# Shared-expert sums of the last two token groups kept in SBUF and added in PSUM, with five shared units after the routed experts

## The chip, the cores and the metric

The kernel runs on one core of a Trainium2 chip. The metric is the device time of one execution in microseconds (us), lower is better. Engines are named as the profile names them: PE (TensorE matmul), PEld (TensorE weight load), DVE (VectorE), ACT (ScalarE), POOL (GpSimd) and SP (SyncE, which here only issues DMAs). Times within the trace are counted from the start of the span.

## What is computed

A block on x of shape (8, 256, 128): a state-space layer with its modulation, and then the mixture of experts that this change is about.

```python
h = _layernorm(x) * (1 + cb) + sb                 # 2048 tokens of 128
sh = gelu(einsum('td,sdh->sth', h, sW1) + sb1)    # 2 shared experts, hidden size 512
shared = (einsum('sth,shd->std', sh, sW2) + sb2).mean(axis=0)
gates = h @ rW + rb                               # 8 experts, the top 2 of each token
w = softmax weights of the two chosen gates
y = einsum('eth,ehd->etd', gelu(einsum('td,edh->eth', h, W1) + b1), W2) + b2
out = x + gb * (shared + sum over the two chosen experts of w * y)
```

## The kernel before

**Shared part.** The 2048 tokens form 4 groups of 512. In a group there are 8 units, one for each of 2 shared experts and each quarter of the hidden size; a unit is an `up` (three matmuls of 512 columns into psU0 or psU1), a gelu on ACT and a `down` (a float32 matmul that adds to psY or psA). A job is a run of units that sums in one bank. There are five: groups 0, 1 and 2 whole, then group 3 in two jobs, the second of which holds the last `BEHIND` = 7 of the 32 units. Units before `BEFORE` = 25 run ahead of the routed experts, the others behind them. ACT takes a finished job out of PSUM into `yT` (`shared_out`, L560). PE turns it to tokens by rows in psT1 (`shared_back`, L1166), and DVE multiplies it by the gate gb and adds it to x2 (`shared_base`, L898 and L905). `yT` has one buffer and psT1 one, so `shared_back(j)` waits for `shared_base(j - 1)` (`base_done`). The bias of the routed experts enters through a matmul on each group's closing unit (L1142), from `shareT`, which DVE copies in `shares_turned`.

**Routed part.** DVE chooses experts and places in four parts of 512 tokens. POOL sends each token's row twice to a table in DRAM with 32 indirect DMAs (`dispatch`, L432), in order of the parts, with the small `ratio` steps (L422), which the weights need, in between. DVE works out the table of tiles in two phases (`tiles(0)`, `tiles(1)`). SP waits for the second, closes the eight regions with a DMA each (L324), waits for the rows of parts 0 to 2 and then fetches tiles of 128 rows (L332). DVE also makes the low halves of the routed first-layer weights (`weights_low`, L910), once ACT has made the high halves.

Then 39 steps follow. In each PE turns one tile's rows (L1240), does the first layer of the one before (L1254 to L1256) and the second layer of the tile two before that (L1268). DVE copies weights and rows for PE, ACT does gelu and the weighted result, and POOL scatters the result to DRAM (L487).

**End.** PE does the late units while the last scatters land and SP reads the results back in eight pieces of 256 tokens (L354). `sum_piece` adds a token's two expert rows in PSUM by identity matmuls: two of 256 columns in a piece (L1300). Pieces 6 and 7 (group 3) also take the late job's part from `yT`, in three matmuls for each 128 tokens (L1305, L1307). DVE multiplies a piece by gb (`gated`, L1044) and adds x2 (`finished`, L1049), and ACT issues its store (L637).

The order on each engine is the order of the code; engines meet by semaphores alone.

Of the kernel before, what the change touches and what calls it, by code (L numbers as in the profile page):

```python
# [40 lines left out]
BEHIND = HC + 3  # L41
# [29 lines left out]
SUMS = 4  # L71
# [27 lines left out]
def program(nc, x, first, wmod, params, consts, rb, w1, w2, b2, out):  # L99
# [3 lines left out]
    with ExitStack() as ctx:  # L103
# [53 lines left out]
        hs, yT = sb("hs", [P, 4, H]), sb("yT", [P, GT * P])  # L157
# [21 lines left out]
        pieceS = [psT2, psV, psA, psG]  # L179
# [72 lines left out]

        def left_behind(lag, end):

            return [j for j, (_, _, last) in enumerate(JOBS[:-2]) if last - 1 + lag >= end]
# [102 lines left out]
        def _(pool):  # L358
# [109 lines left out]
            dispatch(1, range(0, 2))  # L468
            ratio(3)
            dispatch(1, range(2, QT))  # L470
# [30 lines left out]
        def _(act):  # L501
# [50 lines left out]
            def shared_out(j):  # L552

                group, first, end = JOBS[j]
                act.wait_ge(down_done, end)
                act.wait_ge(rw_done, 1)
                if j >= 1:
                    act.wait_ge(yt_done, j)
                if first % UNITS_G == 0:
                    s.activation(yT[:], sharedY[j % 2][:], ACT.Identity, bias=sb2[:, 0:1], scale=1.0 / NS).then_inc(yT_done, 1)  # L560
                else:
                    s.activation(yT[:], sharedY[j % 2][:], ACT.Copy, scale=1.0 / NS).then_inc(yT_done, 1)
# [34 lines left out]
            for j in left_behind(OUT_LAG, BEFORE) + [len(JOBS) - 2]:  # L597
                shared_out(j)
# [34 lines left out]
            shared_out(len(JOBS) - 1)  # L633
# [6 lines left out]
        def _(dve):  # L640
# [339 lines left out]
            weights(PARTS - 1)  # L980
            split_shares(3)
# [4 lines left out]
            shared_base(0)  # L986
# [3 lines left out]
            for u in range(UNITS_G + BACK_LAG, BEFORE + 2):  # L990
                if (j := job_behind(u, BACK_LAG)) is not None:
                    shared_base(j)
            for j in left_behind(BACK_LAG, BEFORE + 2):
                shared_base(j)
# [47 lines left out]
            def gated(n):  # L1042
                dve.wait_ge(summed_done, n + 1)
                tt(mix[:, PIECES[n], :], pieceS[n % SUMS][:, 0:SEQ].rearrange("p (j d) -> p j d", d=D),  # L1044
                   mtab[:, n:n + 1, 3, :].to_broadcast([P, TB, D]), ALU.mult).then_inc(mixed_done, 1)
# [4 lines left out]

            for n in range(len(PIECES) + 1):
                if n < len(PIECES):
                    gated(n)
                if n >= 1:
                    finished(n - 1)

        @block.tensor
        def _(pe):
# [102 lines left out]
            def shared_back(j):  # L1161
                pe.wait_ge(yT_done, j + 1)
                if j >= 1:
                    pe.wait_ge(base_done, j)
                for t in range(GT):
                    last = tr(psT1[:, P * t:P * t + P], yT[:, P * t:P * t + P], c_("ident"))  # L1166
                last.then_inc(yt_done, 1)

            def unit(u, first, end):
# [5 lines left out]
                if (j := job_behind(u, BACK_LAG)) is not None and JOBS[j][1] >= first:  # L1175
                    shared_back(j)
# [53 lines left out]
            for j in left_behind(BACK_LAG, BEFORE + 2):  # L1230
                shared_back(j)
# [11 lines left out]
            def first_layer(t, k):  # L1243
# [3 lines left out]
                if isinstance(t, int) and t + k == 2:  # L1247
                    pe.wait_ge(base_done, len(JOBS) - 1)
# [32 lines left out]
            shared_back(len(JOBS) - 2)  # L1281
# [9 lines left out]
            def sum_piece(n):  # L1291
                pe.wait_ge(s_back[n], 16)
                if n >= SUMS:
                    pe.wait_ge(mixed_done, n + 1 - SUMS)
                behind = n >= 2 * JOBS[-1][0]
                if behind:
                    pe.wait_ge(yT_done, len(JOBS))
                if not behind:
                    for choice in range(TOPK):
                        last = mm(pieceS[n % SUMS][:, 0:SEQ], c_("ident"), back[:, PIECES[n], choice, :], start=choice == 0,  # L1300
                                  stop=choice == TOPK - 1)
                for j in range(TB if behind else 0):
                    o, i = pieceS[n % SUMS][:, D * j:D * j + D], TB * n + j
                    t = i - GT * JOBS[-1][0]
                    mm(o, yT[:, P * t:P * t + P], c_("ident"), start=True, stop=False)  # L1305
                    for choice in range(TOPK):
                        last = mm(o, c_("ident"), back[:, i, choice, :], start=False, stop=choice == TOPK - 1)  # L1307
                last.then_inc(summed_done, 1)

            for n in range(len(PIECES)):  # L1310
# [38 lines left out]
```

## Time and profile before

| | |
|---|---|
| median of 3 runs | 207.28 us (206.44 to 207.54) |
| the profiled execution, its own time | 207.59 us |
| its span, first to last instruction | 205.7 us |
| PE busy | 168.4 us (82%) |
| DVE, POOL, ACT busy | 142.3, 119.7, 109.9 us |

A row of the chain of waits is a start, a duration and the work that the end of the program hung on at that time; a row of the timeline is one group of instructions, with the idle time before it and what ended that in brackets. An engine named at the end of a row's arrow is the one that was waited for.

### The profile page before, as it was taken

The page shows a single profiled execution, that of the slowest core. Times are in us where ns is not written, and L with a number is a line of the kernel's source. Part 1 is how long each engine was busy: PE and PEld are TensorE (multiplying, and loading weights), DVE is VectorE, ACT ScalarE, POOL GpSimd, SP SyncE. Part 2 cuts the span into 40 slices and gives each one's busy share as a digit, 9 for nine tenths or more (in the row PEclk, how much of TensorE's full clock was granted, in tenths as well). Part 3 has the DMA queues.
Part 4 walks back from the last instruction along what each step waited for, and adds up shares of the span by engine and source line. Part 5 has one row for each costly group of instructions (what it writes and reads, how often), then busy time and mean ns, then how long its engine had stood idle before and what let it go on. Part 6 is the DMA issues. An engine that isn't in the chain of part 4 may idle for free.

```text
span 205.7 us, 5098 instructions
## 1 busy us (share of the span) xinstructions
PE 168.4 (82%) x1360; PEld 124.4 (60%) x1360; DVE 142.3 (69%) x602; ACT 109.9 (53%) x297; POOL 119.7 (58%) x166
## 2 busy tenths in 40 slices
PE   0541767759969699997696699999999999989993
PEld 0221555535545335443343599999999999964592
DVE  2999999999896833889643976776676667510073
ACT  2191313454625334477242588888888888864300
POOL 3535458775267883778775047777777777771000
PEclk9999999996999979999699999999999999999998
DMA  6938994001003021011351123222222222000953
GB/s 193 339 135 266 343 396 142 25 27 32 25 5 97 31 79 42 26 52 52 94 131 62 31 65 82 77 77 77 77 71 72 63 67 64 28 20 9 299 193 114
DMA packets 22528, 20.99 MB, mean 102 GB/s; under 512 B 3112, under 2 KB 17756, under 8 KB 22514
## 3 DMA queue, kind: packets, MB, share of 16 engines
q1 hardware_dynamic: 17568, 14.76, 23.7%
q0 software_dynamic: 2272, 4.24, 6.2%
q10 hardware_dynamic: 2674, 1.83, 2.8%
q8 instruction: 6, 0.10, 0.2%
q14 instruction: 8, 0.07, 0.1%
HBM read 13.87 MB, written 6.35 MB: 98 GB/s over the span
## 4 chain that ended last, share of the span: by engine, by line
PE 55%; DVE 31%; issue 5%; POOL 3%; ACT 2%; DMA 1%; DVEq 1%; POOLq 0%
PE psY L1268 9%; PE psG L1268 9%; PE psY L1145 7%; DVE h L804 2%; PE psA L1145 2%; PE psU L1126 2%; DVE xh L798 2%; PE psU L1256 2%; PE psU L1255 2%; PE psU L1254 2%; PE psU L1128 2%; PE psU L1127 2%; DVE pq L776 2%; DVE stats L677 2%; DMA fst<-in_first 1%
## 5 line engine op out<-in xcount | busy, mean ns | idle before, releaser
L487 POOL DMA_INDIRECT expert_results<-pq,to_row x39 | 39.1, 1002 | 21.6 <-issue 11.4
L432 POOL DMA_INDIRECT expert_rows<-rows,pos x32 | 33.4, 1044 | 10.5 <-issue 8.7
L549 ACT ACTIVATE hs<-psU,par 128x512 f32<-128x512 f32 x32 | 21.9, 687 | 24.9 <-PE psU L1128 24.9
L609 ACT ACTIVATE hs<-psU,b_now 128x128 f32<-128x128 f32 x80 | 22.8, 368 | 7.9 <-PE psU L1256 7.7
L1145 PE MATMUL psY<-hs,w_raw 128*128 128x512 f32 x46 | 24.6, 623 | 0.0
L1013 DVE COPY gs<-w1hl 128x1024 f16 x39 | 16.5, 424 | 9.3 <-issue 8.5
L1268 PE MATMUL psY<-gd,hs 128*128 128x128 f32 x160 | 22.2, 281 | 0.0
L1087 PE MATMUL psA<-CTga,gd 128*128 128x128 f32 x64 | 13.0, 366 | 10.6 <-POOL gd L397 8.9
L1268 PE MATMUL psG<-gd,hs 128*128 128x128 f32 x152 | 21.0, 281 | 0.0
L1022 DVE COPY gd<-w_raw 128x512 f32 x39 | 19.0, 486 | 2.0 <-PE psG L1268 1.0
L1268 PEld LDWEIGHTS psY<-gd,hs 128*128 128x128 f32 x160 | 19.4, 192 | 0.0
L1087 PEld LDWEIGHTS psA<-CTga,gd 128*128 128x128 f32 x64 | 11.0, 260 | 12.8 <-POOL gd L397 11.8
L1268 PEld LDWEIGHTS psG<-gd,hs 128*128 128x128 f32 x152 | 18.5, 192 | 0.0
L1254 PE MATMUL psU<-xgT,gs 128*128 128x128 f16 x80 | 14.4, 219 | 0.7 <-DVE xgT L1005 0.7
L1255 PE MATMUL psU<-xgT,gs 128*128 128x128 f16 x80 | 14.4, 219 | 0.0
L1256 PE MATMUL psU<-xgT,gs 128*128 128x128 f16 x80 | 14.4, 219 | 0.0
L1078 PE MATMUL psV<-h1T,par 128*128 128x256 f32 x16 | 8.3, 619 | 6.6 <-DVE pq L776 5.9
L1126 PE MATMUL psU<-h2T,sw1h 128*128 128x512 f16 x32 | 13.1, 409 | 0.6 <-issue 0.5
L609 ACT ACTIVATE hs<-psT,b_now 128x128 f32<-128x128 f32 x40 | 11.4, 368 | 3.6 <-PE psT L1256 3.6
L1127 PE MATMUL psU<-h2T,sw1h 128*128 128x512 f16 x32 | 12.9, 403 | 0.0
L1128 PE MATMUL psU<-h2T,sw1l 128*128 128x512 f16 x32 | 12.9, 402 | 0.0
L480 POOL COPY to_row<-tags 128x1 int32 (+1 forms) x39 | 10.2, 261 | 3.8 <-DVE tags L1007 3.6
(239 smaller groups left out, 449.3 us busy)
## 6 DMA issues: line engine op xcount, KB each, us to landing
w_raw<-in_w SPq DMA_DIRECT2D x20, 256.0 KB, 6.7
xg<-expert_rows SPq DMA_DIRECT2D x39, 65.0 KB, 1.8
mtab<-modulation SPq DMA_DIRECT2D x8, 256.0 KB, 4.6
w_raw<-expert_results SPq DMA_DIRECT2D x8, 256.0 KB, 4.7
x_sb<-in_x SPq DMA_DIRECT2D x4, 256.0 KB, 5.4
rows<-rows SPq DMA_DIRECT2D x8, 128.0 KB, 2.2
out<-w_raw ACTq DMA_DIRECT2D x8, 128.0 KB, 1.9
expert_results<-pq,to_row POOLq DMA_INDIRECT x39
```

The costliest lines, as they stand in the source:

```text
L432: g.indirect_dma_start(rows_dram, bass.IndirectOffsetOnAxis(ap=pos[:, n:n + 1], axis=0), rows[:, i, k, :], None).then_inc(s_sent[q >= EARL ...
L487: g.indirect_dma_start(back_dram, bass.IndirectOffsetOnAxis(ap=to_row[:, n:n + 1], axis=0), yg[:, n, :], None, bounds_check=T * TOPK - 1, ...
L549: s.activation(hs[:, u % 4, :], sharedU[u % 2][:], ACT.Gelu, bias=p_("b1")[:, r:r + 1], scale=1.0 / WSCALE).then_inc(act_done, 1)
L609: last = s.activation(hs[:, n, ch * P:ch * P + P], routedU[n][:, ch * P:ch * P + P], ACT.Gelu, bias=b1_now[:, n, ch:ch + 1], scale=1.0 / W ...
L1022: v.tensor_copy(w2_now[:, n % 2, :], w2_raw[:, bass.ds(e + NS, 1), :]).then_inc(r_second, 1)
L1087: last = mm(psA[:, D * j:D * j + D], gd[:, b % 2, k, P * j:P * j + P], CTga[:, b % 3, :], start=k == 0, stop=k == 1)
L1126: mm(o, sw1h[:, hid], h2T[:, 0, tok], start=True, stop=False)
L1145: mm(sharedY[j % 2][:], w2_raw[:, e, ch * P:ch * P + P], hs[:, u % 4, :], start=u == JOBS[j][1] and q is None, stop=u == JOBS[j][2] - 1).t ...
L1254: mm(o, high, xgT[:, n, 0, :], start=True, stop=False)
L1255: mm(o, high, xgT[:, n, 1, :], start=False, stop=False)
L1256: last = mm(o, low, xgT[:, n, 0, :], start=False, stop=True)
L1268: last = mm(o, hs[:, n, c128], w2_now[:, n % 2, c128], start=ch == 0, stop=ch == HC - 1)
```

## The change

`BEHIND` becomes 5, so that 27 units stand ahead of the routed experts and 5 behind. `yT` gets two buffers. Only groups 0 and 1 (`BACKS` = 2) still go through `shared_back` and `shared_base`; of groups 2 and 3 `yT` keeps the sums, and the late job is added to group 3's by one DVE instruction. At the end `shared_piece` opens the bank of each of the pieces 4 to 7 with a matmul that gives zeros and adds the shared part by two matmuls of 128 columns; `sum_piece` then adds the expert rows with two of 256 columns for every piece. Each of the eight pieces has a bank of its own. On DVE `shared_base(0)` moves ahead of `split_shares(3)` and `tiles(1)`. On POOL the rest of part 1 moves ahead of `ratio(3)`.

```diff
-BEHIND = HC + 3
+BEHIND = HC + 1
+BACKS = NG - 2
...
-        hs, yT = sb("hs", [P, 4, H]), sb("yT", [P, GT * P])
+        hs, yT = sb("hs", [P, 4, H]), sb("yT", [P, 2, GT * P])
...
-        pieceS = [psT2, psV, psA, psG]
+        pieceS = [psT2, psV, psA, psG, psT1, psU0, psU1, psY]
...
-            dispatch(1, range(0, 2))
+            dispatch(1, range(QT))
             ratio(3)
-            dispatch(1, range(2, QT))
             for q in range(2, PARTS):
                 dispatch(q, range(QT))
...
-                if j >= 1:
-                    act.wait_ge(yt_done, j)
...
+                if j >= 2:
+                    act.wait_ge(yt_done, j - 1)
+                s.activation(yT[:, j % 2, :], sharedY[j % 2][:], ACT.Identity, bias=sb2[:, 0:1], scale=1.0 / NS).then_inc(yT_done, 1)
...
             for u in range(BEFORE, UNITS):
                 gelu(u)
-            shared_out(len(JOBS) - 1)
...
             weights(PARTS - 1)
+            shared_base(0)
             split_shares(3)
             tiles(1)
             shares_turned(2)
             for e in range(NE // 2):
                 weights_low(e)
-            shared_base(0)
             for e in range(NE // 2, NE):
                 weights_low(e)
             shares_turned(3)
             for u in range(UNITS_G + BACK_LAG, BEFORE + 2):
-                if (j := job_behind(u, BACK_LAG)) is not None:
+                if (j := job_behind(u, BACK_LAG)) is not None and j < BACKS:
                     shared_base(j)
-            for j in left_behind(BACK_LAG, BEFORE + 2):
-                shared_base(j)
...
-                if isinstance(t, int) and t + k == 0:
-                    shared_base(len(JOBS) - 2)
...
+            dve.wait_ge(down_done, UNITS)
+            dve.wait_ge(yT_done, len(JOBS) - 1)
+            stt(yT[:, 1, :], sharedY[0][:], 1.0 / NS, yT[:, 1, :], ALU.mult, ALU.add).then_inc(yT_done, 1)
             for n in range(len(PIECES) + 1):
...
-            for j in left_behind(BACK_LAG, BEFORE + 2):
-                shared_back(j)
...
             turn_rows(0, 0)
-            shared_back(len(JOBS) - 2)
+            pe.wait_ge(yT_done, len(JOBS) - 1)
             tile_steps(pe, routed)
...
+            def shared_piece(n):
+                mm(pieceS[n][:, 0:SEQ], ones_b[:], lower16[:, 0:1].to_broadcast([P, SEQ]), start=True, stop=False, skip_group_check=True)
+                for j in range(TB):
+                    t = TB * n + j - GT * (n // 2)
+                    mm(pieceS[n][:, D * j:D * j + D], yT[:, n // 2 % 2, P * t:P * t + P], c_("ident"), start=False, stop=False,
+                       skip_group_check=True)
+            def sum_piece(n):
+                behind = n >= 2 * BACKS
+                pe.wait_ge(s_back[n], 16)
+                for choice in range(TOPK):
+                    last = mm(pieceS[n][:, 0:SEQ], c_("ident"), back[:, PIECES[n], choice, :], start=choice == 0 and not behind,
+                              stop=choice == TOPK - 1, skip_group_check=True)
+                last.then_inc(summed_done, 1)
+
+            shared_piece(2 * BACKS)
             for u in range(BEFORE, UNITS + 2):
                 unit(u, BEFORE, UNITS)
+            shared_piece(2 * BACKS + 1)
+            sum_piece(0)
+            sum_piece(1)
+            pe.wait_ge(yT_done, len(JOBS))
+            shared_piece(2 * BACKS + 2)
+            shared_piece(2 * BACKS + 3)
+            for n in range(2, len(PIECES)):
+                sum_piece(n)
```

PE at the hand-over from the shared units to the routed steps, before: the last two units close (L1142, L1145), groups 2 and 3 are turned (L1166), and the first tiles' rows are turned between and behind them (L1240).

```order
L1128 MATMUL psU0<-h2T,sw1l 128x512
L1145 MATMUL psY<-hs,w2_raw 128x512
L1142 MATMUL psY<-shareT,b2s 128x512
L1145 MATMUL psY<-hs,w2_raw 128x512
L1142 MATMUL psA<-shareT,b2s 128x512
L1145 MATMUL psA<-hs,w2_raw 128x512
L1166 MATMUL psT1<-cst,yT 128x128 x4
L1240 MATMUL psT2<-ident16,xg 128x128 x2
L1166 MATMUL psT1<-cst,yT 128x128 x4
L1240 MATMUL psA<-ident16,xg 128x128 x2
L1254 MATMUL psU0<-xgT,gs 128x128
```

The same place now (L1115 to L1117 are the `up`, L1134 the `down`, L1227 the turned rows):

```order
L1117 MATMUL psU1<-h2T,sw1l 128x512
L1131 MATMUL psY<-shareT,b2s 128x512
L1134 MATMUL psY<-hs,w2_raw 128x512
L1115 MATMUL psU0<-h2T,sw1h 128x512
L1116 MATMUL psU0<-h2T,sw1h 128x512
L1117 MATMUL psU0<-h2T,sw1l 128x512
L1134 MATMUL psA<-hs,w2_raw 128x512 x2
L1131 MATMUL psA<-shareT,b2s 128x512
L1134 MATMUL psA<-hs,w2_raw 128x512
L1227 MATMUL psT2<-ident16,xg 128x128 x2
L1227 MATMUL psA<-ident16,xg 128x128 x2
L1241 MATMUL psU0<-xgT,gs 128x128
```

Two more units stand ahead of the first tile, and both turns of yT are gone from there.

DVE between the second table of tiles and the first routed step, before: the table's last cast (L879), the low halves (L910), and the group sums (L898, L905).

```order
L879 CAST tile_i<-tile_f 1x24
L944 COPY shareT<-psT 48x512
L910 SCALAR_TENSOR_TENSOR w1hl<-w_raw,w1hl 128x512 x4
L898 TENSOR_TENSOR sh<-psT,mtab 128x256 x2
L905 TENSOR_TENSOR x<-x,sh 128x512
L910 SCALAR_TENSOR_TENSOR w1hl<-w_raw,w1hl 128x512 x4
L944 COPY shareT<-psT 48x512
L898 TENSOR_TENSOR sh<-psT,mtab 128x256 x2
L905 TENSOR_TENSOR x<-x,sh 128x512
L898 TENSOR_TENSOR sh<-psT,mtab 128x256 x2
L905 TENSOR_TENSOR x<-x,sh 128x512
L278 TENSOR_LOAD expert_i
```

DVE now, first ahead of the second table (which begins with `end_f`), then behind it:

```order
L882 TENSOR_TENSOR rows<-rows,wgt 128x4
L888 TENSOR_TENSOR sh<-psT,mtab 128x256 x2
L895 TENSOR_TENSOR x<-x,sh 128x512
L927 TENSOR_TENSOR share<-pick,rows 128x64
L929 CAST share<-share 128x4x2x16
L930 TENSOR_TENSOR share<-share 128x4x16
L844 TENSOR_TENSOR end_f<-cnt,cst 1x8
```

```order
L869 CAST tile_i<-tile_f 1x24
L934 COPY shareT<-psT 48x512
L900 SCALAR_TENSOR_TENSOR w1hl<-w_raw,w1hl 128x512 x8
L934 COPY shareT<-psT 48x512
L888 TENSOR_TENSOR sh<-psT,mtab 128x256 x2
L895 TENSOR_TENSOR x<-x,sh 128x512
L274 TENSOR_LOAD expert_i
```

Group 0's sum moved ahead of the table; two of the four sums (with the one inside the first routed step) are gone.

PE behind its last unit, before (L1300 one piece; L1305 and L1307 half a piece):

```order
L1145 MATMUL psY<-hs,w2_raw 128x512 x3
L1300 MATMUL psT2<-w1_raw,cst 128x256 x2
L1300 MATMUL psV<-w1_raw,cst 128x256 x2
...
L1300 MATMUL psV<-w1_raw,cst 128x256 x2
L1305 MATMUL psA<-cst,yT 128x128
L1307 MATMUL psA<-w1_raw,cst 128x128 x2
L1305 MATMUL psA<-cst,yT 128x128
```

And now (L1277 the zeros, L1280 the shared part, L1287 the expert rows):

```order
L1134 MATMUL psY<-hs,w2_raw 128x512 x3
L1277 MATMUL psU0<-lower16,ones_b 128x256
L1280 MATMUL psU0<-cst,yT 128x128 x2
L1287 MATMUL psT2<-w1_raw,cst 128x256 x2
L1287 MATMUL psV<-w1_raw,cst 128x256 x2
L1277 MATMUL psU1<-lower16,ones_b 128x256
L1280 MATMUL psU1<-cst,yT 128x128 x2
L1277 MATMUL psY<-lower16,ones_b 128x256
L1280 MATMUL psY<-cst,yT 128x128 x2
L1287 MATMUL psA<-w1_raw,cst 128x256 x2
```

The shared part of four pieces stands among the first sums instead of inside the last two.

## Rows read from the trace of the kernel before

**Rows 1.** Chain of waits, whole program: start us, duration us, what.

```profile
103.13 0.32 PE psU L1126
...
109.45 1.06 PE psA L1145 x2
...
117.91 0.95 PE psY L1268 x8
...
178.40 0.95 PE psG L1268 x8
```

**Rows 2.** Timeline of PE around the hand-over: start, duration, work, idle before.

```profile
99.27 1.08 PE L1166 MATMUL psT<-cst,yT 128*128 128x128 f32 x4 [2.62 <-DVE x L905]
...
112.61 0.63 PE L1166 MATMUL psT<-cst,yT 128*128 128x128 f32 x4 [1.56 <-DVE x L905]
...
113.81 0.23 PE L1254 MATMUL psU<-xgT,gs 128*128 128x128 f16 x1 [0.46 <-DVE xgT L1005]
...
115.00 0.23 PE L1254 MATMUL psU<-xgT,gs 128*128 128x128 f16 x1 [0.23 <-DVE xgT L1005]
...
117.06 0.23 PE L1254 MATMUL psT<-xgT,gs 128*128 128x128 f16 x1 [1.11 <-DVE xgT L1005]
```

**Rows 3.** One stretch: PE, PEld, DVE, ACT, POOL busy, granted clock, DMA share, GB/s.

```profile
99.20:102.80 3.60, 3.53 (x10) 1.90 (x11) 1.78 (x3) 1.13 (x2) 2.68 (x4) 0.59 0.35 105
```

**Rows 4.** Timeline of DVE, second table of tiles and group 0's sum.

```profile
91.09 0.15 DVE L854 TENSOR_TENSOR end_f<-cnt,cst 1x8 f32<-1x8 f32 x1
...
97.66 0.74 DVE L898 TENSOR_TENSOR sh<-psT,mtab 128x256 f32<-128x256 f32 x2
...
99.04 1.94 DVE L910 SCALAR_TENSOR_TENSOR w1hl<-w_raw,w1hl 128x512 f16<-128x512 f32 x3
```

**Rows 5.** Timeline of SP: the DMA issues of its queue.

```profile
96.00 8.50 SPq L324 DMA_DIRECT2D expert_rows<-empty  x8
105.03 12.54 SPq L332 DMA_DIRECT2D xg<-expert_rows  x7
```

**Rows 6.** DMA issues from 92 to 120 us: size, median us to landing.

```profile
xg<-expert_rows SPq DMA_DIRECT2D x9, 65.0 KB, 2.1
```

**Rows 7.** Timeline of ACT: group 3's sum leaves PSUM.

```profile
111.06 0.69 ACT L560 ACTIVATE yT<-psA,sb 128x512 f32<-128x512 f32 x1 [1.21 <-PE psT L1166]
```

**Rows 8.** Timeline of POOL: `ratio(3)`, and a scatter beside the low halves.

```profile
83.03 1.04 POOL L422 TENSOR_TENSOR wgt<-euler,wgt 128x4 f32<-128x4 f32 x1 [3.92 <-DVE wgt L884]
...
95.71 2.86 POOL L432 DMA_INDIRECT expert_rows<-rows,pos  x1 [0.30 <-issue]
98.87 1.08 POOL L432 DMA_INDIRECT expert_rows<-rows,pos  x1 [0.30 <-issue]
```

**Rows 9.** Chain of waits at the end: late units and sums.

```profile
185.69 0.86 PE psY L1145 x2
187.19 0.86 PE psY L1145 x2
...
194.29 0.86 PE psT L1300 x4
...
199.69 0.45 PE psA L1307 x4
```

**Rows 10.** First and last of the eight read-backs: size, us to landing.

```profile
w_raw<-expert_results SPq DMA_DIRECT2D x1, 256.0 KB, 2.9
...
w_raw<-expert_results SPq DMA_DIRECT2D x1, 256.0 KB, 5.4
```

**Rows 11.** Timeline of the end: issues of the read-backs and of the stores.

```profile
188.89 3.97 SPq L354 DMA_DIRECT2D w_raw<-expert_results  x8
...
196.84 7.03 ACTq L637 DMA_DIRECT2D out<-w_raw  x8
```

**Rows 12.** Half a microsecond of the read-back, columns as in rows 3.

```profile
195.50:196.00 0.50, 0.50 (x4) 0.45 (x3) 0.11 (x1) 0.00 (x0) 0.00 (x0) 1.00 1.08 377
```

**Rows 13.** The page's costliest groups: busy us, mean ns, idle before, its releaser.

```profile
L487 POOL DMA_INDIRECT expert_results<-pq,to_row x39 | 39.1, 1002 | 21.6 <-issue 11.4
```

More of the change, by code:

```diff
@@ L70 @@
 PIECES = [slice(TB * b, TB * b + TB) for b in range(BATCH)]
-SUMS = 4
 ROUNDS = SEQ.bit_length() - 1
@@ L251, in program @@
         OUT_LAG, BACK_LAG = 2, 5
-        def left_behind(lag, end):
-            return [j for j, (_, _, last) in enumerate(JOBS[:-2]) if last - 1 + lag >= end]
         def uses(t, k):
@@ L556, in shared_out @@
                 act.wait_ge(rw_done, 1)
-                if j >= 1:
-                    act.wait_ge(yt_done, j)
[L559 to L562, printed above, removed]
+                if j >= 2:
+                    act.wait_ge(yt_done, j - 1)
+                s.activation(yT[:, j % 2, :], sharedY[j % 2][:], ACT.Identity, bias=sb2[:, 0:1], scale=1.0 / NS).then_inc(yT_done, 1)
             act.wait_ge(mods_done, 1)
@@ L596, in _ @@
                     shared_out(j)
-            for j in left_behind(OUT_LAG, BEFORE) + [len(JOBS) - 2]:
-                shared_out(j)
+            shared_out(len(JOBS) - 2)
             def routed_gelu(t, k):
@@ L1043, in gated @@
                 dve.wait_ge(summed_done, n + 1)
-                tt(mix[:, PIECES[n], :], pieceS[n % SUMS][:, 0:SEQ].rearrange("p (j d) -> p j d", d=D),
+                tt(mix[:, PIECES[n], :], pieceS[n][:, 0:SEQ].rearrange("p (j d) -> p j d", d=D),
                    mtab[:, n:n + 1, 3, :].to_broadcast([P, TB, D]), ALU.mult).then_inc(mixed_done, 1)
@@ L1165, in shared_back @@
                 for t in range(GT):
-                    last = tr(psT1[:, P * t:P * t + P], yT[:, P * t:P * t + P], c_("ident"))
+                    last = tr(psT1[:, P * t:P * t + P], yT[:, j, P * t:P * t + P], c_("ident"))
                 last.then_inc(yt_done, 1)
@@ L1174, in unit @@
                     down(u - 2)
-                if (j := job_behind(u, BACK_LAG)) is not None and JOBS[j][1] >= first:
+                if first == 0 and (j := job_behind(u, BACK_LAG)) is not None and j < BACKS:
                     shared_back(j)
@@ L1247, in first_layer @@
                 if isinstance(t, int) and t + k == 2:
-                    pe.wait_ge(base_done, len(JOBS) - 1)
+                    pe.wait_ge(base_done, BACKS)
                 if from_tile(t, k, UNROLL):
@@ L1286, in _ @@
             pe.wait_ge(r_y, TILES)
+            def shared_piece(n):
[12 more added lines that the diff above has]
+            shared_piece(2 * BACKS)
             for u in range(BEFORE, UNITS + 2):
                 unit(u, BEFORE, UNITS)
[L1291 to L1310, printed above, removed]
+            shared_piece(2 * BACKS + 1)
[5 more added lines that the diff above has]
+            for n in range(2, len(PIECES)):
                 sum_piece(n)
```

## The prediction

> **What bounds the kernel now.** I read the chain of waits first, from its end backwards. From 117.91 to 178.40 us it is PE alone, one second layer of the routed experts after another [rows 1]: 35 steps, (178.40 - 117.91) / 35 = 1.728 us each. The change does not touch what PE does in a step. So it has to be judged by when these steps begin and by what follows the last of them.
>
> Ahead of the steps I read PE's timeline for its idle time and who ended it. PE stood for 2.62 us until 99.27 [rows 2], because group 1's sum was to be turned into psT1 and DVE had group 0's sum still to take out; that sum stood behind the second table of tiles and four low halves, from 97.66 to 99.04 [rows 4]. After the pause the granted clock was 0.59 on average in the stretch from 99.20 to 102.80 [rows 3], near the lower of the two levels (1.2 of 2.4 GHz), and the work there took almost twice as long. Later PE waited 1.56 us for group 2's sum, and 1.11 us in the third routed step, where DVE did group 3's sum before the tile's rows [rows 2].
>
> Behind the steps PE has seven late units and eight sums, with no wait for the read-back. Up to 79 us, where POOL comes to part 1, the two kernels do the same.
>
> **The change part by part.**
>
> *The pause and the clock.* On DVE group 0's sum now runs at about 91 us, ahead of the table (`end_f`, 91.09) [rows 4], and its input in psT1 has been there since before. So PE's pause goes: it could have gone on at 99.27 - 2.62 = 96.65. The work from 99.27 to the next unit at 103.13 [rows 1, 2] took 3.86 us; at full clock it is 3.86 x 0.59 = 2.28. Unit 22 then starts at 96.65 + 2.28 = 98.93, which is 4.2 us earlier.
>
> *Two more units ahead.* A unit is 187.19 - 185.69 = 1.50 us [rows 9], so two are 3.0 us of PE, on its path. ACT's gelu and its two takes out of PSUM fit in the same time. The last `down` ended at 109.45 + 1.06 = 110.51 [rows 1]; now at 110.51 - 4.2 + 3.0 = 109.3.
>
> *The hand-over.* The turns of groups 2 and 3 and their sums on DVE go. PE turns the first tile's rows at once and then waits for ACT to take group 3's sum out of psA, which is the bank of the second tile's rows: 0.69 us [rows 7], until 110.0. DVE copies the first tile's rows under this wait, and does nothing else then. The second tile's rows take about 0.3 (half of the 0.63 of four larger turns [rows 2]), so the first layer starts at 110.3 instead of 113.81: 3.5 earlier. The second first layer came 115.00 - 113.81 = 1.19 later, the third 2.06 after that with group 3's sum in between [rows 2]. Without this sum I take 1.19 twice: the third is at 112.7 instead of 117.06, **4.4 us earlier**, and the even steps with it. Ends: 3.5, if the third step keeps its old distance, and 4.9, if it costs 0.7, about what three dozen matmuls and turns need when DVE is ready.
>
> *What lies beside it.* The table of tiles ends later by group 0's sum, 99.04 - 97.66 = 1.38 us [rows 4]. SP is queued behind it: eight closing DMAs from 96.00 and the first fetch at 105.03 [rows 5], so 106.4 now, and landed 2.1 later [rows 6] at 108.5. PE asks for it at 109.3. This costs nothing, with 0.8 us of cover; without cover it would cost what it is late. The shares' copy, right behind the table on DVE, also moves by 1.38. SP's first closing DMA went out on the finished table at 96.00 [rows 5], so the copy is done by about 97.8 now; PE wants it just before unit 22, at about 98.6. POOL no longer stands 3.92 us for `ratio(3)` [rows 8] in the middle of part 1, and its scatters end earlier. POOL is not on the chain there and the first fetch waits for SP, so I count 0; both ends are 0 as long as the rows of parts 0 to 2 land before 106.4, which the earlier scatters make safer. The 1.04 us of `ratio(3)` come later for DVE, by about one microsecond, and DVE asks for them only near 90 us.
>
> *The end.* Two units fewer: -3.0. Pieces 6 and 7 took six matmuls of 128 columns each, and two such take 0.45 [rows 9]: 1.34 for a piece; now they take 0.86 like the rest, 2 x (0.86 - 1.34) = -1.0. New are four shared pieces, each with two of these matmuls (0.45) and the zeros. A bfloat16 matmul of 256 columns next to float32 ones isn't in the trace: the three 16-bit ones of an `up` take 1.50 - 0.86 = 0.64 for 3 x 512 columns [rows 9], so 0.11; the float32 ones of 256 columns take 0.43, so the bounds are 0 and 0.43, and I take 0.11 since the 16-bit row is nearest. 4 x 0.56 = 2.24 (1.8 to 3.5). The addition of the late job on DVE, of the size of ACT's 0.69, lies under the first two sums. ACT's old copy of it lay beside PE too. **The end is 3.0 + 1.0 - 2.2 = 1.8 us shorter** (0.5 to 2.2).
>
> The read-back must keep up. The eight loads are issued from 188.89 and the last at about 192.4 [rows 11]; the first landed after 2.9 us, at 191.8, and the last after 5.4, at 197.8 [rows 10]. On the same clock PE's first sum now wants piece 0 at 194.29 - 3.0 + 2 x 0.56 = 192.4, and the last sum wants piece 7 at about 199.5. The cover is 0.6 us at first and 1.7 at the end.
>
> **Sum:** 4.4 + 1.8 = 6.2 us off the profiled execution's 207.59 (span 205.7), or 201.4. The median of the runs is 0.31 lower, and from it the time is 201.1.
>
> **Rivals.**
>
> *SP sets the hand-over.* The way from table to first rows is serial, and it is now 1.38 us longer with 0.8 us to spare. If the eight closing DMAs take a third longer than 8.50 [rows 5], rows land 2.8 later and PE is 2.0 later: 203.1. For it: everything else in that place got shorter. Against it: nothing in the way itself is new.
>
> *The stores run into the read-backs.* The first store was issued at 196.84 [rows 11], 2.6 us after the first sum began at 194.29, when the last loads were landing. It now comes near 195.0 on that clock, and loads at that time already fill the DMA engines (share 1.08, 377 GB/s [rows 12]). A store is 128 KB for each 0.86 us, 150 GB/s, so the loads would go at some 227, the 2.8 us that they still need from 195.0 become 2.8 x 377 / 227 = 4.6, and the last piece lands 1.8 later with a cover of 1.7. If the mixture also moves less in all, at most the end's gain goes: 202.9. The Trainium skill ("DMA: Bandwidth & Descriptors", Issuing engines are not separate DMA queues) says that DMAs of all queues run on the same 16 engines and interleave. By that rule this sharing happens whichever engine issues the stores; no run here has yet shown the two together.
>
> *Slower.* The steps get longer. Beside four low halves on DVE one scatter took 2.86 us [rows 8] where its neighbours take about 1. In a routed step POOL's scatter takes 1.0 and POOL idles 21.6 / 39 = 0.55 us before it [rows 13], and DVE copies weights all along. Should the earlier start set DVE's copies on the scatters' time so that each loses over 0.55, POOL becomes the bound; 0.19 us more, 39 times, is 7.4, and the time 208.5. It decides from a loss of 0.74 a scatter, or a step of 1.92. Against it: the engines meet in every step by the same semaphores, and 35 steps were even. The Trainium skill ("SBUF — State Buffer", Who interferes with whom) says that DVE and GpSimd share a port pair as an exclusive lock. By that rule the long scatter is a blocked one; the next one, beside three low halves, took only 1.08 [rows 8], so the trace agrees in part.
>
> *The clock doesn't come back.* If PE stands elsewhere before 103 us, say for the shares' copy, the 3.86 - 2.28 = 1.6 us aren't saved: 202.7.
>
> **How the numbers follow.** Forecast 0.68; SP 0.11; stores 0.12; clock 0.06; slower steps 0.03. The forecast's own bounds (3.5 to 4.9 and 0.5 to 2.2) give 200.2 to 203.3, and SP, clock and stores lie in that; the runs before reached 0.8 us below their median, and I take half of that off the lower end: 199.8 to 203.2 holds 8 in 10. About 0.5% (1.0 us) is what a measurement can tell from no change. All cases but the last are faster by more; for combinations of them I leave 0.02 to no change and 0.95 to faster.
>
> **What would show it.** In the changed kernel's trace: no wait of PE near 97 and a clock of 1.00 there; unit 22 near 98.9; first layer near 110.3 and second layers from about 113.5, then 1.728 us a step; the first fetch issued near 106.4 and no PE wait for it; late units and sums on PE without a break, the last sum about 17.6 us after the last second layer. It is wrong if PE waits for fetched rows, if sums wait for read-backs, or if a step is over 1.75.

## The result, and the profile after

The changed kernel takes **198.91 us** at the median of four runs (198.49 to 201.0), against 207.09 for the kernel before beside it; the ratio is 0.9627, with a 95% interval of 0.9555 to 0.9700. The forecast was 201.1, with 199.8 as its low end: the sign was right, and the gain was larger than the range allowed. The profiled execution of the kernel before, 207.59 us, counts as a slow one, since it is over 1.5% above the fastest run of that kernel (204.2), and such runs are left out of the ratios and intervals here, but not out of the medians.

From the page of the changed kernel, its span, the busy times and the granted clock in 40 slices of the span:

```profile
span 197.0 us, 5077 instructions
...
PE 164.0 (83%) x1356; PEld 122.6 (62%) x1356; DVE 140.4 (71%) x597; ACT 108.9 (55%) x296; POOL 124.6 (63%) x166
...
PEclk9999997579996999999999999999999999999998
```

The same clock row of the kernel before:

```profile
PEclk9999999996999979999699999999999999999998
```

Before, the clock is low in three places: slice 10, slice 15 (72 to 77 us; a slice is 205.7 / 40 = 5.14 us) and slice 20 (98 to 103 us, behind the pause that the change removes). After, the slices around 98 us have a 9. But the stretch from 72 to 77 us has a 9 too, and slices 7 to 9 and 13 (59 to 64 us; a slice is 4.93 us) are low instead, **where both kernels do the same work**.

PE's timeline of the changed kernel shows the hand-over (columns as in [rows 2]):

```profile
85.57 0.18 PE L1178 MATMUL psV<-lower,ones_b 128*128 128x40 bf16 x1
...
96.89 0.39 PE L1115 MATMUL psU<-h2T,sw1h 128*128 128x512 f16 x1
...
107.17 0.28 PE L1227 MATMUL psT<-ident,xg 128*128 128x128 f16 x2
108.12 0.29 PE L1227 MATMUL psA<-ident,xg 128*128 128x128 f16 x2 [0.67 <-ACT yT L554]
108.24 0.22 PE L1241 MATMUL psU<-xgT,gs 128*128 128x128 f16 x1
...
109.24 0.23 PE L1241 MATMUL psU<-xgT,gs 128*128 128x128 f16 x1
...
110.03 0.22 PE L1241 MATMUL psT<-xgT,gs 128*128 128x128 f16 x1
...
110.70 1.11 PE L1255 MATMUL psY<-gd,hs 128*128 128x128 f32 x8
```

Unit 22 (96.89) has no wait ahead of it; the only wait at the hand-over is the 0.67 us for group 3's sum. The three first layers come 1.00 and 0.79 us after one another, where [rows 2] had 1.19 and 2.06.

The chain of waits of the changed kernel (columns as in [rows 1]):

```profile
110.87 0.95 PE psY L1255 x8
...
171.36 0.95 PE psG L1255 x8
...
175.78 0.38 ACT pq L610
176.29 0.27 PE psT L1277
...
185.40 0.87 PE psT L1287 x4
...
192.56 0.88 PE psY L1287 x4
```

The 35 steps are (171.36 - 110.87) / 35 = 1.728 us, as before [rows 1]. The last sum ends at 192.56 + 0.88 = 193.44, which is 17.7 us after the last second layer, at whose end ACT begins (175.78). (For one and the same group the chain's start lies up to 0.2 us behind the timeline's; the table below goes by the timeline.)

To see where the time came from, both traces are cut at two places that both kernels have: the first matmul of the fourth `rank` (85.57 above), behind which lies all that the change moves on PE, and the first second layer of the routed experts (110.70 above). `rank` is what PE adds up, once for each of the four parts, to find the places of the tokens. In the kernel before, PE's timeline has at the second and the fourth `rank`, at unit 22 and at the first second layer

```profile
69.23 0.19 PE L1192 MATMUL psV<-picked,lower 128*128 128x32 bf16 x1 [1.88 <-DVE picked L827]
...
87.55 0.18 PE L1189 MATMUL psV<-lower,ones_b 128*128 128x40 bf16 x1
...
103.06 0.39 PE L1126 MATMUL psU<-h2T,sw1h 128*128 128x512 f16 x1
...
117.74 1.11 PE L1268 MATMUL psY<-gd,hs 128*128 128x128 f32 x8
```

In us of the span, one profiled execution each:

| | before | changed | earlier or shorter by | forecast |
|---|---|---|---|---|
| fourth `rank` starts | 87.55 | 85.57 | 1.98 | 0 |
| from there to the first second layer | 30.19 | 25.13 | 5.06 | 4.4 (3.5 to 4.9) |
| from there to the end | 87.96 | 86.30 | 1.66 | 1.8 (0.5 to 2.2) |
| span | 205.7 | 197.0 | 8.7 | 6.2 |

So 2 of the 8.7 us lie in code that the change leaves alone. The experiments had to settle what they are, and whether the other two rows have the parts that the forecast gave them. A second pair of executions, b_again and a_again below, gives 0.25, 5.24 and 1.71 in these rows, 7.2 in all: the later two rows come again, the first does not.

### The profile page after: what moved, and what is told of

It reads as the page before. It is cut to its first block, busy times and chain, and to the rows that moved or that the text cites. A ratio compares the mean times of both kernels' runs of the same rounds, so it can differ in the third digit from the quotient of the medians.

```text
span 197.0 us, 5077 instructions
## 1 busy us (share of the span) xinstructions
PE 164.0 (83%) x1356; PEld 122.6 (62%) x1356; DVE 140.4 (71%) x597; ACT 108.9 (55%) x296; POOL 124.6 (63%) x166
## 4 chain that ended last, share of the span: by engine, by line
PE 63%; DVE 24%; issue 4%; POOL 4%; ACT 2%; DMA 1%; DVEq 0%; POOLq 0%
PE psY L1255 10%; PE psG L1255 9%; PE psY L1134 7%; PE psA L1134 5%; PE psU L1115 3%; DVE h L794 3%; PE psU L1117 3%; PE psU L1116 3%; PE psU L1241 2%; PE psU L1242 2%; PE psU L1243 2%; DVE xh L788 2%; DVE pq L766 2%; POOL expert_rows L428 2%; DVE stats L667 2%
## 5 line engine op out<-in xcount | busy, mean ns | idle before, releaser
L482 POOL DMA_INDIRECT expert_results<-pq,to_row x39 | 38.6, 991 | 17.7 <-issue 11.2
L428 POOL DMA_INDIRECT expert_rows<-rows,pos x32 | 37.4, 1170 | 10.5 <-issue 9.0
L1001 DVE COPY gs<-w1hl 128x1024 f16 x39 | 17.4, 447 | 11.6 <-issue 11.4
L1076 PE MATMUL psA<-CTga,gd 128*128 128x128 f32 x64 | 12.5, 355 | 12.5 <-POOL gd L393 10.7
L1134 PE MATMUL psY<-hs,w_raw 128*128 128x512 f32 x42 | 21.6, 603 | 0.0
L1067 PE MATMUL psV<-h1T,par 128*128 128x256 f32 x16 | 7.4, 555 | 6.6 <-DVE pq L766 5.9
L1115 PE MATMUL psU<-h2T,sw1h 128*128 128x512 f16 x32 | 12.4, 386 | 0.1
L993 DVE COPY xgT<-psT 128x256 f16<-128x256 f16 x20 | 5.8, 291 | 9.3 <-PE psT L1227 8.5
L1117 PE MATMUL psU<-h2T,sw1l 128*128 128x512 f16 x32 | 12.4, 387 | 0.0
L1116 PE MATMUL psU<-h2T,sw1h 128*128 128x512 f16 x32 | 12.4, 387 | 0.0
```

The source lines that it names most:

```text
L428: g.indirect_dma_start(rows_dram, bass.IndirectOffsetOnAxis(ap=pos[:, n:n + 1], axis=0), rows[:, i, k, :], None).then_inc(s_sent[q >= EARL ...
L482: g.indirect_dma_start(back_dram, bass.IndirectOffsetOnAxis(ap=to_row[:, n:n + 1], axis=0), yg[:, n, :], None, bounds_check=T * TOPK - 1, ...
L1076: last = mm(psA[:, D * j:D * j + D], gd[:, b % 2, k, P * j:P * j + P], CTga[:, b % 3, :], start=k == 0, stop=k == 1)
L1115: mm(o, sw1h[:, hid], h2T[:, 0, tok], start=True, stop=False)
L1134: mm(sharedY[j % 2][:], w2_raw[:, e, ch * P:ch * P + P], hs[:, u % 4, :], start=u == JOBS[j][1] and q is None, stop=u == JOBS[j][2] - 1).t ...
```

## The experiments

Three sets of runs, on three chips; the kernel before ran beside each. "From `rank` on" is the time from the fourth `rank` to the end of the span.

| kernel | median us (runs) | ratio to before, 95% | `rank` at | from `rank` on |
|---|---|---|---|---|
| b_again | 206.31 (12) | 0.9995 (0.9948 to 1.0043) | 85.73 | 118.4 |
| a_again | 199.46 (6) | 0.9692 (0.9655 to 0.9730) | 85.48 | 111.4 |
| b_fill | 206.36 (12) | 1.0031 (1.0002 to 1.0060) | 86.92 | 116.8 |
| a_fill | 200.20 (6) | 0.9732 (0.9692 to 0.9771) | 86.96 | 111.4 |
| a_late_sum | 203.66 (4) | 0.9893 (0.9789 to 0.9996) | 85.50 | 115.8 |
| b_early_sum | 202.22 (4) | 0.9854 (0.9796 to 0.9913) | 86.63 | 114.3 |
| a_seven | 201.95 (4) | 0.9888 (0.9804 to 0.9973) | 86.02 | 113.6 |
| a_pool_old | 200.20 (4) | 0.9779 (0.9713 to 0.9845) | 85.57 | 111.7 |
| a_late_fill | 202.02 (6) | 0.9832 (0.9781 to 0.9884) | 85.69 | 114.0 |
| a_third | 199.21 (6) | 0.9700 (0.9654 to 0.9746) | 85.52 | 111.5 |
| a_swap | 199.92 (6) | 0.9735 (0.9692 to 0.9779) | 86.53 | 111.5 |
| a_best | 198.78 (6) | 0.9670 (0.9627 to 0.9713) | 85.56 | 111.7 |

The kernel before, beside them, had medians of 205.74 (23 runs), 205.17 (7) and 205.91 (11).

**What are the 2 us ahead of `rank`?** The first theory: the place where the clock is low in the common code changes from run to run. The rival: the change itself moves it. b_again is the kernel before, unchanged; a_again the changed kernel, unchanged; b_fill and a_fill put nine matmuls into a bank that is free then, so that PE is busy through the wait of 1.88 us ahead of the second `rank`:

```diff
             for n in range(STEPS):
+                if n == 10:
+                    pe.wait_ge(h1T_done, BATCH)
+                    for _ in range(9):
+                        mm(psT1[:], sw1h[:, 0:P], h2T[:, 0, 0:GT * P], start=True, stop=True)
                 if n in (8, 10, 12):
                     rank((n - 8) // 2)
```

b_again:

> The kernel before, unchanged, for a second trace of its first 80 us. In its trace the granted clock was 0.55 to 0.60 from 71 to 75 us, and the fourth rank matmuls (first row L1189) began at 87.55; in the changed kernel's trace the clock was 1.00 there and the same matmuls began at 85.57, although the two programs are the same up to 79 us. Theory 1 (the place of the low clock varies from run to run, with the same instructions): the row begins anywhere from 85.5 to 87.6 in another run, and the time lies between 205.1 and 207.6. Theory 2 (something of the change sets it): the row begins at 87.5 again, and the time is 206.4 to 207.6.

a_again:

> The changed kernel, unchanged, for a second trace. Theory 1 (the low clock before 80 us varies from run to run): rank row at 85.5 to 87.6, times spread from 198.5 to 201.0, each 2 us later row giving a 2 us longer time. Theory 2 (the change keeps the clock up): row at 85.6, times at 198.5 to 199.0.

b_fill:

> The kernel before, with nine matmuls of 512 columns (0.215 us each, 1.9 us in all, into psT1, whose content nobody reads after them) where PE waited 1.88 us for the second part's picks, ahead of the second rank. Theory 1 (the low clock from 71 to 75 us follows this wait): clock 1.00 there, the fourth rank at 85.6 to 85.9, 1.6 us off the time: 205.5. Theory 2 (the clock is low there for another reason): as before, 206.9 to 207.6, or later by what the matmuls delay.

a_fill:

> The changed kernel with the same nine matmuls ahead of the second rank. Theory 1: they take away the slower runs, so 198.5 to 199.2 in every run, with the clock at 1.00 from 71 to 75 us; if PE has no wait there (0.48 us in the first trace) they cost up to 1.4 us at that place and PE catches up in the waits behind it. Theory 2: no effect on the time or a loss of up to 1.4, 198.9 to 200.3.

The windows of the kernel before, three stretches of the common code (columns as in [rows 3]):

```profile
59.00:64.00 5.00, 5.00 (x39) 2.99 (x38) 4.62 (x22) 2.09 (x5) 2.90 (x4) 1.00 0.14 43
71.00:73.00 2.00, 2.00 (x6) 0.63 (x5) 1.86 (x18) 0.75 (x2) 1.70 (x2) 0.60 0.39 114
73.00:75.00 2.00, 2.00 (x6) 0.48 (x4) 1.03 (x6) 0.48 (x1) 1.78 (x3) 0.55 0.19 56
```

The same windows of b_again, which is the same program:

```profile
59.00:64.00 5.00, 5.00 (x25) 2.60 (x24) 4.62 (x22) 0.87 (x2) 2.90 (x4) 0.66 0.18 55
71.00:73.00 2.00, 2.00 (x8) 0.72 (x6) 1.83 (x19) 0.82 (x2) 1.67 (x3) 1.00 0.45 130
73.00:75.00 2.00, 2.00 (x18) 1.15 (x18) 0.88 (x5) 1.31 (x3) 1.80 (x2) 1.00 0.13 39
```

And b_again on PE's timeline, at the second and the fourth `rank`:

```profile
69.05 0.19 PE L1192 MATMUL psV<-picked,lower 128*128 128x32 bf16 x1 [0.18 <-DVE picked L827]
...
85.73 0.18 PE L1189 MATMUL psV<-lower,ones_b 128*128 128x40 bf16 x1
```

With the low clock at 59 to 64 us PE is still at work when DVE's `picked` is ready: the slow stretch has eaten the wait (0.18 us instead of 1.88) and cost nothing, and from 71 to 75 the clock is 1.00. With full clock at 59 to 64 PE arrives early, stands 1.88 us, and the stretch behind, which is on the path, runs at 0.60 and 0.55: 12 of PE's instructions instead of 26 from 71 to 75. `rank` is 1.8 us apart between these two executions of one program (87.55 and 85.73), and the trace of the changed kernel happens to be of b_again's kind (0.67 at 59 to 64, 1.00 from 71 to 75). The first theory stands. The other traces bear it out: of the twelve in which PE's work up to `rank` is as it was (all but b_fill and a_fill), only the first, on which the sum was made, has the low clock at 71 to 75 us. a_seven has full clock at 59 to 64 and the wait as well (1.87 us), but 1.00 from 71 to 75, and its `rank` is at 86.02, 1.5 us ahead of 87.55. It is not the only such place: in a_swap and b_early_sum PE comes 0.8 to 0.9 us later than in b_again to the second `rank` already (69.85 and 69.95 against 69.05), and to the fourth at 86.5 to 86.6.

b_fill did not do what was expected of it, and its median did not fall. In its trace the clock was low at 59 to 64 us (0.66), as in b_again, so there was no wait of 1.88 us to fill. The nine matmuls came on top, and the second `rank` began only behind them:

```profile
68.31 2.11 PE L1211 MATMUL psT<-h2T,sw1h 128*128 128x512 f16 x9
70.25 0.18 PE L1192 MATMUL psV<-picked,lower 128*128 128x32 bf16 x1
```

That is 1.2 us later than in b_again, and so is the fourth (86.92 against 85.73). The clock was 1.00 from 71 to 75, but so it was in b_again without them; whether filling the wait would hold the clock up there, the run does not show. The pause at group 1's turn was there, 2.61 us (its rows are in the last section), and this time the clock behind it stayed up, so the stretch from `rank` on was 1.6 us shorter than in b_again. a_fill is simply 1.4 us late at `rank`, and the same as the changed kernel from there on.

**The pause and its clock.** a_late_sum is the changed kernel with group 0's sum back behind four low halves; a_late_fill is that with eleven matmuls in the pause; b_early_sum is the kernel before with only this sum moved.

```diff
             weights(PARTS - 1)
-            shared_base(0)
             split_shares(3)
             tiles(1)
             shares_turned(2)
             for e in range(NE // 2):
                 weights_low(e)
+            shared_base(0)
```

In a_late_fill, besides:

```diff
                 pe.wait_ge(yT_done, j + 1)
+                if j == 1:
+                    pe.wait_ge(gate_copied, BATCH)
+                    for _ in range(11):
+                        mm(psG[:], sw1h[:, 0:P], h2T[:, 0, 0:GT * P], start=True, stop=True)
                 if j >= 1:
                     pe.wait_ge(base_done, j)
```

In b_early_sum, on the kernel before:

```diff
             weights(PARTS - 1)
+            shared_base(0)
             split_shares(3)
...
                 weights_low(e)
-            shared_base(0)
```

a_late_sum:

> The changed kernel with group 0's sum on DVE back behind four low halves. The two kernels' runs so far have medians near 205.9 (before) and 199.3 (changed). Theory (the terms of the prediction): PE's pause of about 2.5 us and the low clock after it come back, 4.2 us together: 203.5. Rival (the pause was only in front of a wait for SP's first rows, so most of it is hidden once the two group sums are gone from the hand-over): 200 to 201, with a PE wait for fetched rows near 106 us.

a_late_fill:

> As a_late_sum, with eleven matmuls of 512 columns (2.4 us, into psG, whose content nobody reads after them) in PE's pause ahead of group 1's turn. It tells the clock's part of the 4.2 us from the pause's part. Theory: the pause stays but is filled, the granted clock stays at 1.00 from 97 to 103 us, and 1.6 us come back: 202.0 against 203.6. Rival (the clock falls for a reason other than PE's pause): 0.53 at 97 to 100 us again and 203.6.

b_early_sum:

> The kernel before with nothing but group 0's sum moved ahead of the second table of tiles. Theory: 4.2 us of the 6.5: 201.7, no PE wait near 97 us and full clock there. Rival: SP's first rows, 1.4 us later by the moved sum, then set the hand-over (PE would ask for them at about 106.7 and they land near 108): 2.5 to 3 us, 203.2.

a_late_sum, PE's timeline, and a window behind its pause:

```profile
97.11 1.05 PE L1155 MATMUL psT<-cst,yT 128*128 128x128 f32 x4 [2.50 <-DVE x L895]
```

```profile
97.00:100.00 3.00, 2.89 (x8) 1.80 (x9) 1.76 (x3) 0.52 (x1) 2.39 (x3) 0.53 0.36 105
```

a_late_fill, the same window:

```profile
97.00:100.00 3.00, 2.96 (x16) 1.51 (x16) 2.22 (x5) 1.21 (x2) 2.39 (x3) 1.00 0.43 124
```

The pause came back with the sum, at 2.50 us, and the clock behind it fell to 0.53. From `rank` on, a_late_sum takes 4.4 us more than the changed kernel (115.8 against 111.4); the forecast had 4.2. With PE kept busy in the pause the clock is 1.00 and 1.8 us come back (114.0). So in these traces **the step splits into 1.8 us of clock and 2.6 us of standing**, against 1.6 and 2.6 in the working. The sizes agree with b_fill and b_again, the same pause with full and with low clock, which are 1.6 us apart. That it was the filling that held the clock up rests on one trace, and b_fill had full clock behind a pause that nothing filled.

b_early_sum took no pause either and had a clock of 1.00 there, and gained 3.9 us from `rank` on (118.2 to 114.3). By the medians it is 205.17 - 202.22 = 3.0, and the interval of its ratio reaches from 1.8 to 4.2 us, so the times don't tell the theory from the rival. Its PE timeline has the rival's wait:

```profile
107.36 0.28 PE L1240 MATMUL psT<-ident,xg 128*128 128x128 f16 x2 [1.54 <-DMA xg<-expert_rows]
```

PE is now ahead of SP and waits for the first fetched rows. That is the wait of the prediction's first rival, and without further units in front of the routed part it does occur. It costs little here, as it stands in place of the 1.56 us for group 2's sum [rows 2], which comes meanwhile.

**The two units that moved.** a_seven is the changed kernel with seven late units again.

```diff
-BEHIND = HC + 1
+BEHIND = HC + 3
...
+            shared_out(len(JOBS) - 3)
             shared_out(len(JOBS) - 2)
```

> The changed kernel with seven late units again instead of five, all else as changed. By the plain sum of the prediction the two units cost 3.0 us ahead and give 3.0 behind, so 199.3. Rival, from the second trace: the first rows land near 106.3 us, and PE, 3.0 us earlier, would ask for them at 104.2, so it waits 2.1 us and the time is 201.4.

a_seven, PE's timeline at the hand-over:

```profile
106.80 0.28 PE L1228 MATMUL psT<-ident,xg 128*128 128x128 f16 x2 [2.02 <-DMA xg<-expert_rows]
107.76 0.27 PE L1228 MATMUL psA<-ident,xg 128*128 128x128 f16 x2 [0.68 <-DMA xg<-expert_rows]
```

With two units fewer in front, PE arrives early and stands 2.70 us for rows: the steps begin only 0.83 us earlier from `rank` on (24.30 against 25.13), while the end is 2.98 longer (89.28 against 86.30). Moving the units forward is worth 2.2 us, because most of their 3.0 us falls into a wait that would be there otherwise. The prediction counted +3.0 in front and -3.0 behind, which is right for a PE that is never early; it did not say that the first part of its gain would be lost without them.

**The POOL part.** a_pool_old is the changed kernel with POOL's old order.

```diff
-            dispatch(1, range(QT))
+            dispatch(1, range(0, 2))
             ratio(3)
+            dispatch(1, range(2, QT))
```

> The changed kernel with the old order on POOL (the rest of part 1 behind the third ratio). Theory of the prediction: worth nothing, 199.3, since SP is not done with the closing DMAs before the rows have landed. Rival, from the trace of the changed kernel, where a scatter beside the eight low halves took 5.99 us: with POOL 3 us later, more of part 2's scatters stand behind that, the rows of part 2 land near 106 instead of 102.6, after SP's 104.2, and the first fetch is 1.5 to 2 us late: 200.2 to 201.2.

From `rank` on it takes 0.3 us more, and the hand-over hardly moves (first second layer 25.25 after `rank` against 25.13). Its median is 0.7 to 1.0 us over the changed kernel's in the other sets, within what the rival said, but its interval of 0.9713 to 0.9845 overlaps that of a_again, and the wait that the rival names is not in its trace. The part is worth 0 to 0.3 us by the trace and is not resolved by the times.

**Can the hand-over's last wait go?** a_swap exchanges two banks, so that the second tile's rows don't need group 3's bank; a_best is a_swap without the matmuls of zeros. a_third is the changed kernel beside them.

```diff
-        routedU = [psU0, psU1, psT1, psV]
-        routedT = [b[:].bitcast(F16) for b in (psT2, psA)]
+        routedU = [psU0, psU1, psT1, psA]
+        routedT = [b[:].bitcast(F16) for b in (psT2, psV)]
...
+                if isinstance(t, int) and t + k == 0:
+                    pe.wait_ge(yT_done, len(JOBS) - 1)
                 o = routedY[n % 2][:, 0:D]
...
-            pe.wait_ge(yT_done, len(JOBS) - 1)
```

In a_best, besides:

```diff
-                mm(pieceS[n][:, 0:SEQ], ones_b[:], lower16[:, 0:1].to_broadcast([P, SEQ]), start=True, stop=False, skip_group_check=True)
...
-                    mm(pieceS[n][:, D * j:D * j + D], yT[:, n // 2 % 2, P * t:P * t + P], c_("ident"), start=False, stop=False,
+                    mm(pieceS[n][:, D * j:D * j + D], yT[:, n // 2 % 2, P * t:P * t + P], c_("ident"), start=j == 0, stop=False,
                        skip_group_check=True)
```

a_third:

> The changed kernel once more, beside the two versions below on the same chip: 198.5 to 201.0, median near 199.3; from the fourth rank (first row L1178) to the end of the span 111.4 us as in its two traces.

a_swap:

> The changed kernel with psV and psA exchanged between the tiles' turned rows and the first layer, so that the second tile's rows no longer wait for group 3's sum to leave psA; the wait moves ahead of the first second layer. Theory: PE's 0.67 us wait there goes, DVE's copy of the first rows is then last, and 0.4 us are won: rank to end 111.0, time 198.9. Rival: the rows of the second tile, which land near 106.9, or DVE's copies take its place: 0 to 0.1.

a_best:

> a_swap, and the four matmuls of zeros left out: the first of a piece's two shared matmuls opens the bank, and the second writes its own columns. Theory: 4 x 0.11 us of PE at the end: rank to end 110.6, 0.8 us below the changed kernel, 198.5. Rival: the sums then come to the read-backs sooner and wait for them (cover of 0.3 us at piece 0 in the trace): 0.1 to 0.3 of the 0.44 are lost.

a_swap, PE's timeline of the same place:

```profile
108.24 0.27 PE L1227 MATMUL psV<-ident,xg 128*128 128x128 f16 x2
...
108.79 0.23 PE L1241 MATMUL psU<-xgT,gs 128*128 128x128 f16 x1 [0.28 <-DVE xgT L993]
...
110.19 0.23 PE L1241 MATMUL psU<-xgT,gs 128*128 128x128 f16 x1 [0.45 <-DVE xgT L993]
```

The 0.67 us wait for ACT is gone and two waits for DVE's copies, 0.73 together, are there instead; from `rank` on nothing is gained (111.5 both; forecast 111.0), which is what the rival said. The wait had hidden DVE's copy. Its median, 199.92, is over a_third's, with intervals that overlap. In a_best the stretch from the first shared piece to the end is 20.33 us instead of 20.71, about the price of the zeros (four times the 0.11 between the zeros at 184.68 and the next matmul at 184.79). But from `rank` on its trace takes 111.7 us where 110.6 was forecast, as PE came late to the third second layer: ahead of it, PE waited for fetched rows,

```profile
113.87 0.28 PE L1227 MATMUL psV<-ident,xg 128*128 128x128 f16 x2 [0.23 <-DMA xg<-expert_rows]
```

and that layer began 2.31 us after the one before it instead of 1.73. No rival had this wait, and it stands in none of the changed kernel's three traces. Its median is 0.4 us below a_third's, but the intervals overlap (0.9627 to 0.9713 and 0.9654 to 0.9746): whether it beats the changed kernel stays open.

## Why the prediction was right and where it was wrong

**The step that failed is the base**: "Up to 79 us, where POOL comes to part 1, the two kernels do the same." They issue the same work there, but the sum was made against one execution, 207.59 us, and a median of three runs, 207.28, as if the same work took the same time. In the 53 runs of the unchanged kernel in the three sets (41 of the kernel beside them and 12 of b_again) the times go from 204.2 to 207.8, and the medians of the sets are 205.2 to 206.3. The profile and the runs that were shown first lie at the upper end of that: the lowest of those runs is 206.44, and 19 of the 53 are as long or longer. One mechanism is shown, in two traces: the low clock ahead of `rank`, worth 1.8 us by its place (1.5 against a_seven). Whether it makes the whole spread was not traced run by run, and that the first runs were all long ones is bad luck as far as is known. The range had room for 0.4 us of it at the low end.

The Trainium skill ("TensorE: Matmul & The Clock Gate", Part 1: The HAM clock gate) says that what sets the clock runs freely and does not start afresh with the kernel, so that the same kernel has another number of slow matmuls from one run to the next. The traces agree: 0.55 to 0.60 at 71 to 75 us in one execution, 1.00 there and 0.66 at 59 to 64 in another of the same program.

Beside the result the gain was 207.09 - 198.91 = 8.2, with three of the four runs before being those that the sum was made on. Against the sets' medians it is 205.74 - 199.46 = 6.3 and 205.91 - 199.21 = 6.7 us; the forecast was 6.2. Of the 2.2 us by which 201.1 missed 198.91, then, some 1.4 are the base (207.28 against 205.9); the rest is 0.1 to 0.5 us of gain (the hand-over, below) and the place of those four runs in the kernel's own spread, 0.3 and 0.55 below the medians of a_third and a_again.

**The hand-over was undersized**: "Without this sum I take 1.19 twice". The distances were 1.00 and 0.79 us, so that the even steps begin 5.06 us earlier by the profiled pair (5.24 by the second pair), over the upper end of 4.9. That end let the third first layer come 0.7 after the second, and kept 1.19 for the second; both shrank. The 1.19 had 0.23 us of waiting for DVE's copy in it [rows 2], and no such wait stands there in the changed kernel. (A first layer is a dozen matmuls, not the three dozen of the working; 0.79 is what they and the turned rows take.)

**What held.** The pause and the clock: unit 22 at 96.89 instead of 103.06, 6.2 us earlier, of which 1.98 are the base, so 4.2 for 4.2, and a_late_sum puts the step at 4.4; the granted clock is 1.00 from 94 to 103 us. The second tile's turned rows wait for ACT as foreseen (0.67 us). POOL's part, counted at 0, was 0 to 0.3. The steps kept 1.728 us, so the slower rival did not come. At the end 1.66 us for 1.8, with the zeros at the 0.11 that a 16-bit matmul had suggested.

SP's cover held. The queue of the changed kernel (columns as in [rows 5]):

```profile
95.18 8.49 SPq L320 DMA_DIRECT2D expert_rows<-empty  x8
104.23 5.53 SPq L328 DMA_DIRECT2D xg<-expert_rows  x6
```

The first fetch is issued at 104.23, where 106.4 less the base's 1.98 would be 104.4, and PE shows no wait at 107.17. a_seven and b_early_sum show that the rival's wait is real and near: without the two units PE waits 2.70 and 1.54 us.

The stores do meet the read-backs. The last read-back of the changed kernel, and the stores' queue:

```profile
w_raw<-expert_results SPq DMA_DIRECT2D x1, 256.0 KB, 5.9
```

```profile
187.95 7.19 ACTq L627 DMA_DIRECT2D out<-w_raw  x8
```

The first store goes out at 187.95, while loads still land; the last load, issued at about 185.3, takes 5.9 us instead of the 5.4 of [rows 10] and is there at 191.2, 1.2 us ahead of the last sum (192.39). The rival had 1.8 us more, and the cover held. Even the 0.5 is not shown to be the stores' price: the last load takes 6.1 us in b_again, the kernel before, and 5.2 in a_third, the changed one. The Trainium skill ("DMA: Bandwidth & Descriptors", Issuing engines are not separate DMA queues), which the prediction cites, says that the queues share the engines; the trace has both queues' transfers under way from 187.95 on, with the engines full (share 1.03 to 1.09 from 188 to 190 us), but no loss that can be told from the spread between executions.

## What to carry to other kernels

Trace and time the kernel before more than once, and compare the granted clock of the code that a change does not touch, before a sum is made against it: here one program's executions are up to 3.6 us apart (2.9 without the six longest of the 53), about half of what the change brings. Work moved from behind to in front costs little where it falls into a wait (a_seven: 0.8 us for two units of 1.5), so ask what PE would be early for; a gain upstream can end in a wait at the next transfer (a_seven 2.70 us, b_early_sum 1.54) unless something fills the time. A wait that another engine uses for its own copy (a_swap) is not free time.

## What the runs showed of the hardware that was not expected

- **A pause alone does not settle the clock.** Pauses of 2.62, 2.61 and 2.50 us at the same place were followed by a low clock (0.59 in [rows 3], 0.68 in b_again, 0.53 in a_late_sum); b_fill had one of 2.61 us and full clock behind it, as its PE timeline and window show. The shorter wait ahead of the second `rank` went both ways too: 1.88 us and then 0.60 and 0.55 in the kernel before, 1.87 us and then 1.00 in a_seven.

```profile
98.64 0.63 PE L1166 MATMUL psT<-cst,yT 128*128 128x128 f32 x4 [2.61 <-DVE x L905]
```

```profile
97.00:100.00 3.00, 1.36 (x8) 1.06 (x9) 2.97 (x7) 0.05 (x1) 2.39 (x3) 1.00 0.35 103
```

- **A scatter can stand for as long as DVE's run of low halves lasts.** With eight of them in a row, instead of four, one of POOL's scatters in the changed kernel took 5.99 us where its neighbours take about 1; it was 2.86 beside four [rows 8]. POOL's and DVE's timelines:

```profile
92.90 0.96 POOL L428 DMA_INDIRECT expert_rows<-rows,pos  x1 [0.30 <-issue]
94.17 5.99 POOL L428 DMA_INDIRECT expert_rows<-rows,pos  x1 [0.30 <-issue]
100.46 1.42 POOL L428 DMA_INDIRECT expert_rows<-rows,pos  x1 [0.30 <-issue]
...
94.44 4.88 DVE L900 SCALAR_TENSOR_TENSOR w1hl<-w_raw,w1hl 128x512 f16<-128x512 f32 x8
```

The scatter ends 0.84 us after the last of the eight (94.17 + 5.99 against 94.44 + 4.88), and the one beside four in the kernel before 0.83 us after the last of those (95.71 + 2.86 against 95.26 + 2.48); in the eight further traces looked at it is 0.83 to 0.85. But beside the next three low halves of the kernel before a scatter took only 1.08 [rows 8], so such a run does not hold every scatter, and why is open. It cost nothing here: SP issues the first fetch 0.56 us behind the closing DMAs, where the kernel before took 0.53 [rows 5]. It is the mechanism of the prediction's slower rival, in a place off the path.
